# Edge stage of a graph network: sums within partitions ahead of two products, instead of eight products with one-hot windows

## What was changed

- A partition's eight edges are consecutive and sorted by destination. For each partition the message is now summed over all eight columns (part 1) and, after a multiplication by "destination equals that of column 0", over those of the first node (part 0).
- Two one-hot rows replace eight: part 1 has the node of the last column; part 0 the node of the first column minus the node of the last. Two products of 128x65 with 128x48 give the window sum. Where all eight edges have one node, the row of part 0 is zero.
- This holds when a partition has at most two nodes in a group. A check ahead of the stage counts the elements that equal neither end, and feeds the flag that selects the general path.
- TensorE takes the window sum of group h at the start of slot h + 1, not at the end of slot h; VectorE adds the sum of group h - 1 after the message and the new sums of group h, not before them.
- The copy of the 48-wide ramp in PSUM is gone; the comparisons read it from SBUF.

```diff
@@ -328,7 +328,9 @@
         attrT = [edge_buf(EJ * F) for _ in range(RING)]
         zs, ex, rl = ([edge_buf(EJ * F) for _ in range(2)] for _ in range(3))
         msg = [edge_buf(EJ * (F + 1)).rearrange("p (j f) -> p j f", j=EJ) for _ in range(RING)]
-        hot = [edge_buf(EJ * WIN).rearrange("p (j n) -> p j n", j=EJ) for _ in range(RING)]
+        first_msg = edge_buf(EJ * (F + 1)).rearrange("p (j f) -> p j f", j=EJ)
+        part_sums = [edge_buf(2 * (F + 1)).rearrange("p (a f) -> p a f", a=2) for _ in range(RING)]
+        part_hot = [edge_buf(2 * WIN).rearrange("p (a n) -> p a n", a=2) for _ in range(RING)]
         attr = [edge_buf(EJ * F) for _ in range(2)]
         attr += [ar1[:, i * EJ * F:(i + 1) * EJ * F] for i in range(DEEP - 2)]
         dst_row = edge_buf(EG, 1).bitcast(I32)
...
@@ -348,6 +350,7 @@
         iota_p = edge_buf1(PWIN)
         assert at1[0] <= 3 * SRC_BLOCKS * H // 2 + 2 * NCH * H + NCH * F
         in_window = zs[0].bitcast(mybir.dt.uint8)[:, 0:NEG * EJ]
+        two_ends = [z.bitcast(mybir.dt.uint8)[:, 0:NEGC * EJ] for z in zs]
 
         cnt_ps = [bank(f"cnt_ps{i}", [P, 512]) for i in range(2)]
         firsts_diag, ones_f = aggS[:, 0, 0:P], aggS[:, 1, 0:CH]
...
@@ -1635,11 +1638,11 @@
                 ins.then_inc(z_ready, 1)
 
             def window_sums(h):
-                pe.wait_ge(msg_made, h + 1)
+                pe.wait_ge(parts_made, h + 1)
                 if h >= 1:
                     pe.wait_ge(acc_added, CONV_ADDS[h - 1])
-                for j in range(edges_of(h)):
-                    ins = pe.matmul(agg3_ps[0:F + 1, 0:WIN], msg[h % RING][:, j, :], hot[h % RING][:, j, :], start=(j == 0), stop=(j == edges_of(h) - 1))
+                for a in range(2):
+                    ins = pe.matmul(agg3_ps[0:F + 1, 0:WIN], part_sums[h % RING][:, a, :], part_hot[h % RING][:, a, :], start=(a == 0), stop=(a == 1))
                 ins.then_inc(seg_ready, 1)
 
             def turn_unit(u):
...
@@ -1730,6 +1733,8 @@
                     spread_lanes(k - 1)
 
             for h in range(NEGC):
+                if h > 0:
+                    window_sums(h - 1)
                 for k in SLOT_STEPS[h][:1]:
                     unit_step(k, False)
                 for n in fin_stage(h, 3):
...
@@ -1747,7 +1752,6 @@
                     unit_step(k, True)
                 for n in fin_stage(h, 0):
                     fin_sums(n)
-                window_sums(h)
                 for k in SLOT_STEPS[h][1:]:
                     if k < UNITS:
                         turn_unit(k)
...
@@ -1756,6 +1760,7 @@
                 fin_sums(n)
                 fin_turn(n)
                 fin_product(n)
+            window_sums(NEGC - 1)
             pe.wait_ge(acc_added, ADDS)
             fin_alone(NFIN - 1)
 
...
@@ -2163,6 +2168,17 @@
             dve.tensor_scalar(in_window, flat, float(WIN), None, ALU.is_ge, ALU.add, accum_out=chk[:, 6:7]).then_inc(chkB_made, 1)
             dve.wait_ge(chkB_made, 2)
             dve.tensor_tensor(chk[:, 7:8], chk[:, 5:6], chk[:, 6:7], ALU.subtract).then_inc(chkB_made, 1)
+            dve.wait_ge(chkB_made, 3)
+            at_first, at_last = (t.rearrange("p (g j) -> p g j", j=EJ) for t in two_ends)
+            for part, w in ((slice(0, NEGC - 1), EJ), (slice(NEGC - 1, NEGC), TJ)):
+                to = drel[:, PG:NEG, :][:, part, 0:w]
+                n = part.stop - part.start
+                dve.tensor_tensor(at_first[:, part, 0:w], to, to[:, :, 0:1].to_broadcast([P, n, w]), ALU.is_equal)
+                step(dve.tensor_tensor(at_last[:, part, 0:w], to, to[:, :, w - 1:w].to_broadcast([P, n, w]), ALU.is_equal))
+            both = slice(0, (NEGC - 1) * EJ + TJ)
+            step(dve.tensor_tensor(two_ends[0][:, both], two_ends[0][:, both], two_ends[1][:, both], ALU.max))
+            step(dve.tensor_scalar(two_ends[1][:, both], two_ends[0][:, both], 0.0, None, ALU.is_equal, ALU.add, accum_out=chk[:, 4:5]))
+            dve.tensor_tensor(chk[:, 7:8], chk[:, 7:8], chk[:, 4:5], ALU.subtract).then_inc(chkB_made, 1)
             dve.wait_ge(chkB_sum, 1)
             step(dve.tensor_tensor(chk_p[0:1, 0:1], t2_ps[0:1, 0:1], chk_p[0:1, 2:3], ALU.add))
             for n in range(NFIN - 1):
...
@@ -2182,12 +2198,22 @@
                 cols = slice(0, edges_of(h) * F)
                 dve.tensor_tensor(cnt_ps[h % 2][:, cols], cnt_ps[h % 2][:, cols], gath[h % DEEP][:, cols], ALU.add).then_inc(z_made, 1)
 
-            def make_hot(h):
+            def make_parts(h):
                 if h >= RING:
                     dve.wait_ge(seg_ready, h - RING + 1)
-                w = edges_of(h)
-                dve.tensor_tensor(hot[h % RING][:, 0:w, :], agg3_ps[:, WIN:2 * WIN].unsqueeze(1).to_broadcast([P, w, WIN]),
-                                  drel[:, PG + h, 0:w].unsqueeze(2).to_broadcast([P, w, WIN]), ALU.is_equal).then_inc(hot_made, 1)
+                w, k = edges_of(h), h % RING
+                step(dve.tensor_scalar(part_hot[k][:, 1, :], iota_w[:, :], drel[:, PG + h, w - 1:w], None, ALU.is_equal))
+                dve.scalar_tensor_tensor(part_hot[k][:, 0, :], iota_w[:, :], drel[:, PG + h, 0:1], part_hot[k][:, 1, :], ALU.is_equal, ALU.subtract)
+
+            def sum_parts(h):
+                w, k = edges_of(h), h % RING
+                dve.wait_ge(msg_made, h + 1)
+                dve.scalar_tensor_tensor(first_msg[:, 0:w, :], drel[:, PG + h, 0:w].unsqueeze(2).to_broadcast([P, w, F + 1]), drel[:, PG + h, 0:1],
+                                         msg[k][:, 0:w, :], ALU.is_equal, ALU.mult).then_inc(dve0, 1)
+                n0[0] += 1
+                dve.tensor_reduce(part_sums[k][:, 1, :], msg[k][:, 0:w, :].rearrange("p j f -> p f j"), AX_X, ALU.add)
+                dve.wait_ge(dve0, n0[0])
+                dve.tensor_reduce(part_sums[k][:, 0, :], first_msg[:, 0:w, :].rearrange("p j f -> p f j"), AX_X, ALU.add).then_inc(parts_made, 1)
 
             def make_message(h):
                 dve.wait_ge(selu_act, h * 2 + 2)
...
@@ -2283,7 +2309,6 @@
                 fin_inverse(slice(i % NSB, i % NSB + 1), roots)
                 fin_rows(i)
 
-            step(dve.tensor_copy(agg3_ps[:, WIN:2 * WIN], iota_w[:, :]))
             for h in range(NEGC):
                 if h < 2:
                     split_p(h)
...
@@ -2291,10 +2316,11 @@
                 if h == 1:
                     dve.wait_ge(unit_set, UNIT_SET + 3)
                     step(dve.tensor_copy(agg_ps[:, PWIN:2 * PWIN], iota_p))
+                make_parts(h)
+                make_message(h)
+                sum_parts(h)
                 if h > 0:
                     add_sums(h - 1)
-                make_hot(h)
-                make_message(h)
                 for k in SLOT_STEPS[h]:
                     if 1 <= k < UNITS + 1:
                         make_lanes(k - 1)
```

More of the change, by code:

```diff
@@ L461, in build @@
         pairs_begun = sem("pairs_begun")
-        (attr_turned, attr_moved, z_ready, z_made, selu_act, hot_made, msg_made, seg_ready, acc_added) = (sem(n) for n in (
-            "attr_turned", "attr_moved", "z_ready", "z_made", "selu_act", "hot_made", "msg_made", "seg_ready",
+        (attr_turned, attr_moved, z_ready, z_made, selu_act, parts_made, msg_made, seg_ready, acc_added) = (sem(n) for n in (
+            "attr_turned", "attr_moved", "z_ready", "z_made", "selu_act", "parts_made", "msg_made", "seg_ready",
             "acc_added"))
@@ L1615, in _ @@
             pe.matmul(t2_ps[:, TOTALS:TOTALS + NR * NCELL], ones16[:, :], pm_total[:, :, :], start=True, stop=True, skip_group_check=True).then_inc(bases_ready, 1)
-            pe.wait_ge(chkB_made, 3)
+            pe.wait_ge(chkB_made, 4)
             pe.matmul(t2_ps[0:1, 0:1], chk[:, 7:8], ones_c[:, :], start=True, stop=True).then_inc(chkB_sum, 1)
```

## What the kernel has to compute

```python
out = jnp.concatenate([x[row], edge_attr], axis=1)
out = jax.nn.selu(out @ W1a + b1a) @ W1b + b1b
summed = jax.ops.segment_sum(out, col, num_segments=x.shape[0])
counts = jax.ops.segment_sum(jnp.ones((out.shape[0],), out.dtype), col, num_segments=x.shape[0])
mean = summed / jnp.maximum(counts, 1.0)[:, None]
```

## The kernel as it stood

| | before |
|---|---|
| median of 3 runs | 3115.03 us (3109.04 to 3122.09) |
| the profiled execution's own time | 3093.2 us |
| its span in the trace | 3091.3 us |
| mean granted clock of TensorE | 0.821 |
| TensorE busy | 2278.4 us (74%) |
| VectorE busy | 1556.9 us (50%) |
| ScalarE busy | 986.1 us (32%) |
| GpSimd busy | 1821.0 us (59%) |

### Profiler output for the unedited kernel

How to read it: one execution, slowest core, us unless ns; L and a number is a source line. 1 busy time by engine, 2 the same in 40 slices (tenths; PEclk the granted TensorE clock), 3 DMA queues, 4 the chain that set the end, 5 groups by cost and what they waited for, 6 DMA issues and landing times.

```text
span 3091.3 us, 53194 instructions
## 1 busy us (share of the span) xinstructions
PE 2278.4 (74%) x18382; PEld 1654.6 (54%) x18382; DVE 1556.9 (50%) x3098; ACT 986.1 (32%) x2255; POOL 1821.0 (59%) x1853
## 2 busy tenths in 40 slices
PE   2999999978788888367768776777767777755642
PEld 1555555544444444356656555555656565655642
DVE  6899999724344344444444444444444444432422
ACT  3777777500000000322222222222222222222212
POOL 6457675455555555666666666666666666666664
PEclk9999999979899898567787787887877787776555
DMA  7567777755956542332222222222222222211111
GB/s 251 192 199 229 231 231 230 231 162 132 209 197 200 187 161 82 87 91 62 55 60 53 61 55 57 61 55 58 55 60 57 57 60 51 62 47 42 42 33 39
DMA packets 478172, 346.45 MB, mean 112 GB/s; under 512 B 357844, under 2 KB 428687, under 8 KB 474253
## 3 DMA queue, kind: packets, MB, share of 16 engines
q1 hardware_dynamic: 367443, 272.49, 30.3%
q0 software_dynamic: 54240, 57.23, 7.3%
q10 hardware_dynamic: 56250, 13.52, 2.1%
HBM read 200.58 MB, written 142.39 MB: 111 GB/s over the span
## 4 chain that ended last, share of the span: by engine, by line
issue 33%; POOL 16%; DMA 8%; POOLq 1%; DVE 0%; PE 0%; ACT 0%; DVEq 0%
POOL A_sb L985 16%; DMA A_sb<-source_terms,src_cur 8%; POOLq L984 0%; POOLq L983 0%; POOLq L992 0%; POOLq L993 0%; POOLq L1002 0%; PE agg_ps L1642 0%; PE u_ps L1694 0%; PE v_ps L1712 0%; PE t_ps L1703 0%; ACT A_sb L1228 0%; DVEq L2201 0%; DVE cnt_ps L2183 0%; DVE A_sb L2196 0%
## 5 line engine op out<-in xcount | busy, mean ns | idle before, releaser
L985 POOL DMA_INDIRECT A_sb<-source_terms,src_cur x1172 | 1114.3, 951 | 705.4 <-issue 543.6
L932 POOL DMA_INDIRECT sorted_edges<-pm_row,pm_to x440 | 482.8, 1097 | 302.3 <-DVE pm_to L1990 159.9
L2183 DVE TENSOR_TENSOR cnt_ps<-cnt_ps,A_sb 128x512 f32<-128x512 f32 x147 | 102.2, 695 | 722.7 <-DMA A_sb<-source_terms,src_cur 704.7
L1866 DVE TENSOR_TENSOR arena<-iota_code,arena 128x2048 f16<-128x2048 f16 (+1 forms) x392 | 438.4, 1186 | 26.2 <-PE cnt_ps L1413 24.0
L1642 PE MATMUL agg_ps<-A_sb 128*65 128x48 f32 x2344 | 207.9, 251 | 297.5 <-DVE A_sb L2196 212.5
L1080 ACT ACTIVATE A_sb<-cnt_ps 128x392 f32 (+1 forms) x784 | 384.8, 498 | 120.2 <-PE cnt_ps L1413 70.4
L1542 PE MATMUL agg_ps<-A_sb,arena 128*128 128x448 f16 x1911 | 398.6, 365 | 19.5 <-DMA A_sb<-counts_matrix 11.2
L1226 ACT ACTIVATE A_sb<-cnt_ps 128x512 f32<-128x512 f32 x147 | 87.6, 596 | 910.0 <-DVE cnt_ps L2183 859.3
L1642 PEld LDWEIGHTS agg_ps<-A_sb 128*65 128x65 f32 x2344 | 191.0, 167 | 324.8 <-DVE A_sb L2196 226.3
L1413 PE MATMUL cnt_ps<-arena 128*128 128x98 f16 x3136 | 281.1, 213 | 31.0 <-ACT A_sb L1080 25.3
L1413 PEld LDWEIGHTS cnt_ps<-arena 128*128 128x128 f16 x3136 | 190.0, 100 | 212.5 <-issue 167.4
(11 more groups left out here) (308 smaller groups left out, 3398.6 us busy)
## 6 DMA issues: line engine op xcount, KB each, us to landing
counts_matrix<-A_sb SPq DMA_DIRECT2D x14, 5488.0 KB
A_sb<-counts_matrix SPq DMA_DIRECT2D x12, 5488.0 KB
arena<-in_edge_attr_dram SPq DMA_DIRECT2D x96, 256.0 KB
sorted_edges<-zrow SPq DMA_DIRECT2D x11, 1716.0 KB
A_sb<-source_terms,src_cur POOLq DMA_INDIRECT x1172
arena<-sorted_edges SPq DMA_DIRECT2D x143, 128.0 KB
overlapping_rows<-A_sb SPq DMA_DIRECT2D x1, 13056.0 KB, 39.4
A_sb<-in_edge_attr_dram SPq DMA_DIRECT2D x50, 256.0 KB
```

The source lines that it names most:

```text
L932: pool.indirect_dma_start(out=sorted_d, out_offset=bass.IndirectOffsetOnAxis(ap=pm_to[:, k, j:j + 1], axis=0), in_=pm_row[:, k, j, :], in_ ...
L985: pool.indirect_dma_start(out=gath[k][:, j * F:(j + 1) * F], out_offset=None, in_=p_d, in_offset=bass.IndirectOffsetOnAxis(ap=src_cur[k][: ...
L1866: ins = dve.tensor_tensor(hot_rows[:, slots], iota_code[:, 0:n, :].unsqueeze(1).to_broadcast([P, AT_ONCE * SUB // 2, n, 2]), turned[:, bas ...
```

## Timing with the edit

New time over old: 1.0035, so close to no change.

| | before | changed |
|---|---|---|
| median of 42 runs each | 3106.51 us | 3116.55 us |
| lowest to highest | 3092.93 to 3126.56 | 3093.53 to 3134.09 |
| the profiled execution's own time | 3093.2 us | 3139.5 us |
| GpSimd from first to last gather of the stage | 1818.3 us | 1832.2 us |
| from the last gather's start to the end | 19.0 us | 20.9 us |

The ratio is 1.0035, interval 1.0022 to 1.0048: about 11 us slower, a third of a per cent (10 us between the two medians). The two profiled executions lie at opposite ends: the one before is as fast as the fastest of its 42 runs, the changed one is slower than all of its 42. 30.6 us of the 46 us between their spans are there before the first gather of the stage (1254.0 us against 1284.6 us), in code that is the same.

A forecast was written before the change was run, and what follows sets the result against it. The prediction took the gather to bound the edge stage, hiding VectorE's additions and TensorE's saving. About 1 us at the last group and 1 us for the check gave 3115 + 2 = 3117 us, range 3103 to 3134.

The forecast's parts named there:

- The gather as the bound: Edge stage: GpSimd's indirect DMAs, 1.54 to 1.55 us each, 12.4 us per group of eight, set the pace, not products or VectorE.
- VectorE's additions hidden: Edge stage: VectorE gains about 2.2 us net per group, some 320 us in 147 groups, inside its 4.8 us wait.
- TensorE's saving off the path: Edge stage's window matmuls: three quarters go, about 1.1 us of TensorE per group, without shortening the path.
- The last group: End of the stage, half group: operations 1.2 us and later window add 0.3 us, less 0.8 us of matmuls, about +1 us.
- The contention with GpSimd: Edge stage: VectorE's new SBUF operations could hold up GpSimd's descriptor work 0.3 us a group, 45 us in all, to 3160 us.
- The check: Node check before the stage: four passes over 1172 elements, at most some 6 us, mostly ahead of first gathered rows; booked 1 us.

## Review

### Why the prediction was right, and which term was mis-sized

The change replaces eight one-hot products of a group by two over sums within partitions. The prediction said 3117 us, within 0.5% of before. It came out at 1.0035 of the kernel before, 1.0022 to 1.0048. The near match of 3117 and 3116.6 us is partly chance: it forecast +2 us, and the difference measured over 42 runs is about 11 us; the three runs that it started from had a median of 3115 us, and the 42 have 3106.5 us. A start too high made up for a difference too small.

**The gather as the bound: right.** GpSimd issued 259 gathers in 400 us before and 257 after. With half of the gathers of all but six groups left out in both kernels, the changed one took 2725 us and the one before 2471 us, one execution each. So the change costs 254 us where the gathers do not set the pace, and their pace hides nearly all of that. (A group's gathers wait for VectorE's sum of the group six earlier, not five, as the description of the kernel before has it: the code waits until `g - DEEP + 1` sums are made, with `DEEP` 6.)

**VectorE's additions hidden: right, though their size was too small.** The prediction booked 2.2 us net per group; it is 3.4 us added less 0.55 us removed, 2.8 us. The reductions were put at 0.7 us each by size and measured 1.06 us; the up to 0.3 us of waiting that it allowed the two small comparisons did not come (0.24 and 0.27 us in the mean). It stayed hidden: VectorE's wait for the gathered rows fell from 705 to 354 us, and with both reductions done twice it fell to 107 us while the time rose by only about 7 us, less than the two intervals can tell apart.

**TensorE's saving off the path: right.** The prediction put it at 1.1 us per group. The line of window products went from 207.9 to 69.4 us, 0.9 us per group, and the gathers came no sooner. TensorE's whole busy time fell by less, 12 us in those 400 us: the granted clock between 2300 and 2700 us went from 0.78 to 0.76, between its levels of 1.2 and 2.4 GHz (1.0 is the upper one), and the other matmuls took longer (the attribute product 342 ns before, 354 ns after).

**The last group: right in kind, 1.9 us in place of 1.** From the start of the last gather to the end it is 20.9 us after 19.0 us. Its terms were 1.2 us for three half-size operations, 0.3 us for a later addition and 0.8 us less of matmuls. The three operations took 1.7 us (0.49, 0.59 and 0.58 us), and the matmuls fell by 0.5 us only, from 1.11 to 0.65 us. From the last message to the last addition it is 3.5 us after 1.9; the other 0.3 us is VectorE coming later to the last sum with the gathered rows.

**The contention with GpSimd: this term failed.** VectorE's new operations, which read and write SBUF, could hold up GpSimd's issues. The sum had nothing for it; it stood only as the strongest way to slower, 0.3 us in every group and 45 us in all. The main cause of the 11 us is that some gather issues of GpSimd (the instructions that start the indirect DMAs) became longer: those longer than 1.1 us went from 3 to 18 of 1172, and their excess over the usual 0.95 us from 5.0 to 14.4 us, +9.4 us. With the 1.9 us at the end that is 11.3 us.

The same two traces, one of each kernel, differ by more: 13.9 us in the stage (1818.3 and 1832.2 us) and 1.9 us at the end, 15.8 us. Most of the other 4.5 us are ordinary issues that took 947 ns in place of 944, 3.5 us in all; this is not put down to the change, since the kernel before with half of its gathers has 947 ns too. Nor do the 11 us lie ahead of the first gather: the kernel with the sums cut to two columns has the changed kernel's code there, and took 1.0005 of the time before.

Of the 9.4 us, 4.1 us lie beside the masked product, 2.9 us beside older operations near the end, the scaling of the output rows, which now meet issues at other offsets, and 2.1 us beside the new check. The check was booked as 1 us, mostly ahead of the first gathered rows; its four passes of 1.4 us do hide, but two of them held an issue for 1.87 and 2.14 us.

Two runs show it as cause. With the masked product alone done twice (0.76 us more per group) the kernel took 1.013 of the time before (1.0093 to 1.0166), 29 us more than the changed one, and the excess of long issues rose by 25.7 us, which is the 25.5 us by which the stage grew. With the masked product and the reductions cut to two of eight columns it took 1.0005 (0.9987 to 1.0023), and the excess fell to 6.9 us. Which slots collide is a matter of phase: with one reduction put ahead of the masked product the collisions moved to other slots, and the time stayed (1.0053, 1.0034 to 1.0073). How the 9.4 us divide among the masked product, the scaling and the check rests on one trace; none of the three was taken away alone.

The trace tells when a collision counts. In the changed kernel every masked product that started 0.13 to 0.60 us before an issue lengthened it (12 cases), to between 0.98 and 1.46 us, the more the later the product started, and the issue ended about 0.82 us after the product. 137 of the 147 masked products started within an issue (from 0.01 us before its start to 0.90 us into it): that issue took 0.95 to 0.96 us, and the product its usual 0.76 us. So an issue is held only by a masked product that is running when it starts and still some 0.15 us later (one that had begun only 0.08 us before did not hold it), and the price of these is 4 us in all and not 0.3 us in each group. In which slots the product falls there is a matter of timing, which the prediction did not work out.

The Trainium skill, page "SBUF — State Buffer", section "Who interferes with whom", states that a VectorE instruction with two SBUF inputs contends with a GpSimd instruction that reads SBUF, and that `tensor_reduce` on trn2 never contends. The traces agree on both, the gather being an instruction that takes its row numbers from an SBUF tile (`src_cur`): 1.43 us beside the masked product, 0.95 to 0.96 us for the 147 issues of the changed kernel that ran mostly beside a reduction and beside no masked product. They differ from what the same section infers, that `tensor_tensor` does not hold up a DMA issued by GpSimd: beside the check's `tensor_tensor` passes the issues took 1.87 and 2.14 us. The same page, section "SBUF: two separate sides", says that the one to start first holds the pair of ports for the whole instruction and the other fully blocks. The held issues fit this, since they end only after the product; the 137 masked products that began within an issue do not, they were not lengthened (0.76 us).

### What to carry to other kernels

Find what paces a stage before pricing a change in it: here a stretch with much less TensorE and VectorE work and the same 1.55 us per gather told that 300 to 400 us of moved work would be nearly hidden; it came to 11 us. Then ask what the added work does to the pacer itself; operations with two SBUF sources beside GpSimd's indirect DMAs are the ones to look for, and they count only where they run across the start of an issue. To find the cause of an effect of 0.3%, double one suspected operation and add up by how much the pacer's instructions grow: here the sum (25.7 us) agreed with the growth of the stage (25.5 us).

### Not expected

A held issue does not wait for a fixed time: it ends 0.81 to 0.84 us after the VectorE operation ends, with a two-source pass of 3.4 us as with one of 0.76 us (4.17 us and 1.43 us long). The issue's own length differs a little from one trace to another. Its median is 944 ns before, with doubled reductions and with the swapped order; it is 947 ns in the changed kernel, with the masked product doubled, with the sums over two columns, and in the kernel before with half of its gathers. Over 1172 issues that is 3.5 us. Each program was traced once, and no run here says what sets it.
